# Cross attention in 32-row tiles of four masked heads, with a gathering matmul per unit

**Trace summary.** One profiled execution on the slowest core, in us unless ns is written; L12 is line 12 of the kernel. 1 busy time (PEld: TensorE's weight loads), 2 busy tenths in 40 slices (PEclk: granted clock), 3 DMA queues, 4 the chain that ended last, 5 costly groups with the idle time before them and its releaser, 6 DMA issues.

```text
span 101.1 us, 2503 instructions; the slowest of 8 cores (97.4 to 101.1 us)
## 1 busy us (share of the span) xinstructions
PE 73.7 (73%) x923; PEld 55.2 (55%) x924; DVE 73.7 (73%) x233; ACT 57.3 (57%) x158; POOL 28.8 (28%) x63
## 2 busy tenths in 40 slices
PE   5926998994980749846879329956999989765660
PEld 5915465783950627434628229946787765452330
DVE  4762325699999999999496304986699879978851
ACT  5063468985670357994007977046989897433510
POOL 3320000000000300000075001907898757548210
PEclk9995569999999999995579965599999999998555
DMA  1599159409858600000000000000000000000000
GB/s 40 172 119 159 54 160 315 155 5 277 268 80 274 199 9 6 3 6 0 0 0 3 0 0 0 0 0 6 0 0 0 0 0 3 6 0 0 0 26 26
DMA packets 4691, 6.00 MB, mean 59 GB/s; under 512 B 1432, under 2 KB 3624, under 8 KB 4520
## 3 DMA queue, kind: packets, MB, share of 16 engines
q1 hardware_dynamic: 4680, 5.85, 22.2%
HBM read 5.57 MB, written 0.28 MB: 58 GB/s over the span
## 4 chain that ended last, share of the span: by engine, by line
DVE 39%; PE 27%; ACT 15%; issue 6%; POOL 5%; DMA 3%; SPq 2%; DVEq 0%; POOLq 0%; ACTq 0%
PE ps L350 7%; PE ps L507 4%; ACT pb L714 4%; DVE yt L1035 4%; DVE pr_s L1026 4%; PE ps L357 3%; DMA lay_s<-in_lay 3%; DVE DG L932 3%; PE ps L521 2%; PE ps L535 2%; POOL pb L821 2%; DVE gh L939 2%; ACT feat L627 2%; DVE KQ L922 2%; ACT Qx L613 2%
## 5 line engine op out<-in xcount | busy, mean ns | idle before, releaser
L714 ACT ACTIVATE pb<-ps,mx 128x128 f32<-128x128 f32 x32 | 11.3, 378 | 3.8 <-DVE mx L1171 3.8
L350 PE MATMUL ps<-xT,wqk_s 128*128 128x256 f32 x32 | 10.8, 486 | 2.4 <-ACT xT L618 2.0
L922 DVE SCALAR_TENSOR_TENSOR KQ<-feat 128x512 f32<-128x512 f32 x8 | 5.5, 691 | 7.5 <-ACT feat L627 7.5
L627 ACT ACTIVATE feat<-ps 128x512 f32<-128x512 f32 x16 | 8.4, 593 | 3.3 <-PE ps L350 3.3
L357 PE MATMUL ps<-ones 128*128 128x128 f32 x48 | 9.5, 370 | 1.0 <-DVE ones L908 1.0
L507 PE MATMUL ps<-Kx,Qx 128*128 128x128 f32 x64 | 9.0, 288 | 1.7 <-ACT pb L714 1.5
L350 PEld LDWEIGHTS ps<-xT,wqk_s 128*128 128x128 f32 x32 | 7.1, 241 | 5.3 <-ACT xT L618 2.2
L357 PEld LDWEIGHTS ps<-ones 128*128 128x128 f32 x48 | 9.0, 283 | 1.3 <-DVE ones L908 1.0
L507 PEld LDWEIGHTS ps<-Kx,Qx 128*128 128x128 f32 x64 | 8.2, 203 | 2.3 <-issue 2.3
L821 POOL TENSOR_TENSOR pb<-pb,rden 128x512 f32<-128x512 f32 x7 | 7.9, 1124 | 5.1 <-DVE rden L1176 4.9
L800 POOL TENSOR_TENSOR xs<-xs,rows 128x128 f32<-128x128 f32 x2 | 0.9, 474 | 27.9 <-DMA rows<-in_xbo 27.9
(11 more groups left out here) (147 smaller groups left out, 174.3 us busy)
## 6 DMA issues: line engine op xcount, KB each, us to landing
ctx_s<-in_ctxT SPq DMA_DIRECT2D x1, 1024.0 KB, 7.9
fw_f<-in_fw SPq DMA_DIRECT2D x1, 768.0 KB, 10.6
wqk_s<-in_wqk SPq DMA_DIRECT2D x2, 256.0 KB, 4.0
wqk_s<-in_wqk SPq DMA_DIRECT2D x1, 512.0 KB, 8.2
wv_s<-in_wv SPq DMA_DIRECT2D x1, 512.0 KB, 12.3
wo_s<-in_wo SPq DMA_DIRECT2D x1, 512.0 KB, 5.6
tri_s<-in_tri SPq DMA_DIRECT2D x2, 128.0 KB, 10.4
xw_s<-in_xw SPq DMA_DIRECT2D x1, 256.0 KB, 7.8
```

Source lines behind the costliest of these rows:

```text
L350: mm = nc.tensor.matmul(p_qk[:, u % 2, TOK * a:TOK * a + TOK], wqk_s[:, u, a, :], xT[:, :], start=True, stop=True)
L627: nc.scalar.activation(dst[:, u % 2, :].rearrange("p (b a t) -> p a b t", a=2, t=T), src, function).then_inc(done, 1)
L714: last = nc.scalar.activation(pb[:, u % 2, i, :], p_s[:, u % 2, P * i:P * i + P], ACT.Exp, bias=mx[:, u % 2, i:i + 1], scale=-1.0, accum_o ...
L922: nc.vector.scalar_tensor_tensor(out=KQ[:, u // PC, :, SLOTS[u % PC]].rearrange("p b a t -> p b (a t)"), in0=ex[:, u % 2, :].rearrange("p ...
```

**Timings so far.**

| what | us |
|---|---|
| time, median of 3 runs (lowest, highest) | 102.65 (102.04, 102.83) |
| the profiled execution's own time | 102.9 |
| its span, slowest of 8 cores (97.4 to 101.1) | 101.1 |
| PE busy, PEld busy | 73.7, 55.2 |
| DVE busy | 73.7 |
| ACT busy | 57.3 |
| POOL busy | 28.8 |

**Task.**

```python
x = x + _L0_attn_ref(_layernorm(x), L0_attn_w_qkvb, L0_attn_w_o, L0_attn_ln_g, L0_attn_ln_b)
x = x + _L0_xattn_ref(_layernorm(x), ctx_1024, mask, fside, WQ_w, WQ_b, WK_w, WK_b, WV_w, WV_b, WO_w, WO_b)
x = x + _L0_ffn_ref(_layernorm(x), L0_ffn_w_gate, L0_ffn_w_up, L0_ffn_w_down)

def _L0_xattn_ref(x, kv, mask, attn_bias, ...):      # x, kv (16, 128, 128), 16 heads of 8
    Q = (x @ WQ_w.T + WQ_b).reshape(b, sq, H, DK).transpose(0, 2, 1, 3)
    K = (kv @ WK_w.T + WK_b).reshape(b, sk, H, DK).transpose(0, 2, 1, 3)
    V = (kv @ WV_w.T + WV_b).reshape(b, sk, H, DK).transpose(0, 2, 1, 3)
    T = jnp.einsum('bhqd,bhkd->bhqk', Q, K) / math.sqrt(DK)
    T = T + attn_bias[:, None, :, :]
    m2 = jnp.einsum('bi,bj->bij', mask, mask)
    T = jnp.where(m2[:, None, :, :] == 0, -1000000000.0, T)
    out = jnp.einsum('bhqk,bhkd->bhqd', softmax(T), V).transpose(0, 2, 1, 3).reshape(b, sq, E)
    return out @ WO_w.T + WO_b
```

**Change tried.** The cross attention is laid out anew. A score matmul now takes a tile of 32 array rows (four heads of 8) and writes 64 rows (four masked copies of the query by 16 sequences) of scores; a unit is one group of four heads in one half of the batches. The masked copies come from four query matmuls per tile with zero-padded weights. The side input is no longer a matmul operand: VectorE adds it, multiplies by the row mask and takes the smallest in one instruction per 128 keys. The sum of the exponentials comes from a column of ones beside the values, and the division is folded into picking the own heads. One matmul per unit gathers the four masked copies, and VectorE turns the result in 32x32 blocks, once per tile. The context projections, their copies and the mean of the weights stand earlier, GpSimd works out the weights' scale, the rounded weights are clipped in bf16, and matmuls on ones stand in several waits of TensorE. Part of the input and output transfers are issued by ScalarE. The diff, cut to its core:

```diff
+        p_x1T = [ps[:, 2 + j, 0:P] for j in range(TILES)]
+        p_q = [[ps[:, 4 + 2 * j + n, 0:2 * P] for n in range(2)] for j in range(TILES)]
+        p_s = [ps[:, k, :] for k in range(4)]
+        p_pt = [ps[:, k, :] for k in (4, 5)]
+        p_pv = ps[:, 6, 0:CT * VW].rearrange("p (i f) -> p i f", i=CT)
+        p_oT = ps[:, 7, 0:P]
...
+            act.dma_start(xs[:, 1, :], x[1]).then_inc(x_in[1], 16)
+            act.dma_start(id_s[:, :], ident).then_inc(id_in, 16)
...
+            for n in range(2):
+                context_keys(n)
+                context_values(n)
+            pe.wait_ge(wsum_ready, 3)
+            produced(nc.tensor.matmul(take(("wmean",))[:, 0:3], ones[:, :], wsum[:, :], start=True, stop=True), ("wmean",))
+            for n in range(2, 4):
+                context_keys(n)
+                context_values(n)
...
+                keep_warm((2, 6)[c], 1)
...
-            pe.wait_ge(wsum_ready, 3)
-            produced(nc.tensor.matmul(take(("wmean",))[:, 0:3], ones[:, :], wsum[:, :], start=True, stop=True), ("wmean",))
...
+            keep_warm(16, 1)
+            drained(pe, ("wmean",))
+            for n in range(2, 4):
+                drained(pe, ("xk", n))
+                drained(pe, ("xv", n))
+            pe.wait_ge(wq_ready, 2)
             for j in range(TILES):
                 pe.wait_ge(x1n_ready, j + 1)
-                nc.tensor.transpose(p_x1T, x1n[:, j, :], id_s[:, :]).then_inc(x1T_full, 1)
-                keep_warm(WARM)
+                nc.tensor.transpose(p_x1T[j], x1n[:, j, :], id_s[:, :]).then_inc(x1T_full, 1)
+                if j == 0:
+                    keep_warm(WARM, 1)
+            for j in range(TILES):
                 pe.wait_ge(x1T_ready, j + 1)
-                if j >= 1:
-                    pe.wait_ge(qraw_ready, j)
...
+                for h in range(HG):
+                    mm = nc.tensor.matmul(p_q[j][h // 2][:, P * (h % 2):P * (h % 2) + P], wq_s[:, P * h:P * h + P],
+                                          x1T[:, P * j:P * j + P], start=True, stop=True)
+                    if h % 2 == 1:
+                        mm.then_inc(xq_full, 1)
+            keep_warm(WARM, 1)
+            def scores(p):
+                u = 2 * p
+                if p == 0:
+                    pe.wait_ge(qx_act, TILES)
+                    pe.wait_ge(qx_dve, TILES)
+                if p >= 2:
+                    pe.wait_ge(s_ready, u - 2)
+                j = u // GH
+                for i in range(CT):
+                    for k in range(T2):
+                        for n in range(2):
+                            g, t = u % GH + n, CT * j + i + TP * k
+                            r = slice(32 * g, 32 * g + 32)
+                            mm = nc.tensor.matmul(p_s[(u + n) % 4][64 * k:64 * k + 64, NB * i:NB * i + NB],
+                                                  Qx[r, t].rearrange("p h b -> p (h b)"), Kx[r, t, :], start=True, stop=True)
                 mm.then_inc(s_full, 1)
             def turn_probs(u):
-                if u < UNITS - 1:
-                    pe.wait_ge(pn_pool, u + 1)
-                else:
-                    pe.wait_ge(pn_dve, 1)
+                pe.wait_ge(p_ready, u + 1)
                 if u >= 2:
                     pe.wait_ge(pt_ready, u - 1)
-                for i in range(4):
-                    mm = nc.tensor.transpose(p_pt[:, u % 2, P * i:P * i + P], pb[:, u % 2, i, :], id_s[:, :])
+                for i in range(CT):
+                    mm = nc.tensor.transpose(p_pt[u % 2][:, P * i:P * i + P], pb[:, u % 2, i, :], id_s[:, :])
                 mm.then_inc(pt_full, 1)
             def weigh_values(u):
                 pe.wait_ge(pt_ready, u + 1)
-                if u % 2 == 0:
-                    drained(pe, ("xv", u // 2))
                 if u == 0:
-                    drained(pe, ("xk", 3))
-                if u >= 2:
...
+                    pe.wait_ge(vx_ones, 1)
+                if u >= 1:
+                    pe.wait_ge(om_ready, u)
+                j, g = u // GH, u % GH
+                for i in range(CT):
+                    for k in range(T2):
+                        mm = nc.tensor.matmul(p_pv[64 * k:64 * k + 64, i, :], pt[:, u % 2, i, 64 * k:64 * k + 64],
+                                              Vx[:, CT * j + i + TP * k, g, :], start=True, stop=True)
                 mm.then_inc(pv_full, 1)
+            def gather_heads(u):
+                pe.wait_ge(om_ready, u + 1)
+                if u == 0:
+                    pe.wait_ge(rsel_ready, 1)
+                if u == GH:
+                    pe.wait_ge(o2T_ready, 1)
+                g = u % GH
+                nc.tensor.matmul(p_oT[32 * g:32 * g + 32], rsel[:, :, :].rearrange("p k b -> p (k b)"),
+                                 om[:, u % 2].rearrange("p i h d -> p (i h d)"), start=True, stop=True).then_inc(oT_full, 1)
...
-            for i in range(UNITS + 3):
-                if i < UNITS:
...
+            scores(0)
+            scores(1)
+            keep_warm(4 * WARM, 7)
+            for u in range(UNITS):
+                turn_probs(u)
+                if u in (1, 3):
+                    scores(u // 2 + 2)
+                if u >= 1:
+                    weigh_values(u - 1)
+                if u >= 2:
+                    gather_heads(u - 2)
+                if u == GH + 1:
+                    begin_cross(0)
+                if u == GH + 2:
                     project_cross(0)
+            begin_cross(1)
+            weigh_values(UNITS - 1)
+            gather_heads(UNITS - 2)
             turn_rows(0)
+            gather_heads(UNITS - 1)
             gate_up(0)
             project_cross(1)
-            keep_warm(2 * WARM, 1)
+            keep_warm(2 * WARM, 7)
...
             def copy_keys(n):
                 filled(act, ("xk", n))
-                for e in range(2):
-                    r = slice(64 * e, 64 * e + 64)
...
+                freed(nc.scalar.activation(Kx[:, 4 * n:4 * n + 4, :].rearrange("p t k -> p (t k)"), bank(("xk", n)),
+                                           ACT.Identity, bias=xc_s[:, 1:2]), ("xk", n))
             def copy_context_values(n):
                 filled(act, ("xv", n))
-                freed(nc.scalar.activation(Vx[:, 4 * n:4 * n + 4, :].rearrange("p t f -> p (t f)"),
-                                           bank(("xv", n)), ACT.Copy), ("xv", n))
+                freed(nc.scalar.activation(Vx[:, 4 * n:4 * n + 4].rearrange("p t g f -> p (t g) f")[:, :, 0:VW - 1],
+                                           bank(("xv", n)).rearrange("p (a f) -> p a f", f=VW - 1), ACT.Copy), ("xv", n))
...
-            act.wait_ge(rows_in, 64)
-            copy_keys(0)
...
             act.wait_ge(fw_in, 16)
             for k in range(3):
                 nc.scalar.activation(fw_b[:, k, :], fw_f[:, k, :], ACT.Abs, accum_out=wsum[:, k:k + 1]).then_inc(wsum_ready, 1)
+            act.wait_ge(rows_in, 64)
+            for n in range(2):
+                copy_keys(n)
+                copy_context_values(n)
+            filled(act, ("wmean",))
+            freed(nc.scalar.activation(wraw[:, :], bank(("wmean",))[:, 0:3], ACT.Copy, scale=1.0 / (FF * D)), ("wmean",))
+            act.wait_ge(ones_set, 1)
+            nc.scalar.activation(bv[:, :], ones[:, :], ACT.Identity, scale=xc_s[:, 2:3]).then_inc(bv_ready, 1)
+            for n in range(2, 4):
+                copy_keys(n)
+                copy_context_values(n)
             act.wait_ge(wsc_ready, 1)
             act.wait_ge(wsum_ready, 3)
             act.wait_ge(const_set, 4)
             for k in range(3):
                 nc.scalar.activation(fw_f[:, k, :], fw_f[:, k, :], ACT.Identity, bias=round_s[:, 0:1],
-                                     scale=wsc[:, k:k + 1]).then_inc(fw_rounded, 1)
-            for k in range(3):
...
+                                     scale=wsc[:, k:k + 1]).then_inc(fw_scaled, 1)
+            act.wait_ge(fw_scaled, 3)
+            nc.scalar.activation(fw_b[:, :, :].rearrange("p k n -> p (k n)"), fw_f[:, :, :].rearrange("p k n -> p (k n)"),
+                                 ACT.Copy, bias=-ROUND).then_inc(fw_rounded, 1)
             for j in range(TILES):
                 act.wait_ge(x1T_full, j + 1)
-                nc.scalar.activation(x1T[:, P * j:P * j + P], p_x1T, ACT.Copy).then_inc(x1T_ready, 1)
-            copy_keys(3)
-            act.wait_ge(ones_set, 1)
-            nc.scalar.activation(bv[:, :], ones[:, :], ACT.Identity, scale=xc_s[:, 2:3]).then_inc(bv_ready, 1)
+                nc.scalar.activation(x1T[:, P * j:P * j + P], p_x1T[j], ACT.Copy).then_inc(x1T_ready, 1)
+            for j in range(TILES):
+                act.wait_ge(xq_full, 2 * j + 1)
+                act.wait_ge(qb_ready, 1)
+                for h in range(2):
+                    last = nc.scalar.activation(Qx[:, :, h, G8 * j:G8 * j + G8],
+                                                p_q[j][0][:, P * h:P * h + P].rearrange("p (b t) -> p t b", t=T),
```

(159 more changed lines are left out.)

266 lines of the change are left out of this document (71 added, 195 removed).

**After the run.** Slower: a run takes 3.5% more time than it did.

| | before | after |
|---|---|---|
| time, median of 6 runs each (lowest, highest), us | 102.82 (102.04, 103.09) | 106.61 (106.07, 108.29) |
| ratio, with its 95% interval | | 1.035 (1.029 to 1.040) |
| span of the slowest core in the profiled execution, us | 101.1 | 104.6 (core 4) |
| first scores, mean of the 8 cores, us from the start | 63.4 | 56.8 |
| first scores to the end of the second half's projection, mean of the 8 cores, us | 24.4 | 32.3 |

The change is slower by 3.5%. The scores do start earlier. The time is lost behind them, in the eight units. The profiled execution after took 106.42 us. In some executions a few cores run at a lower granted clock than the others and the time is longer, in this profiled one those of one die; the ratios leave such executions out, and what is told here of the kernel after holds on all eight of its cores.

What follows compares the result with a forecast made beforehand. Bounds named: ScalarE's path before the first scores, then eight units taking 24.2 us. The sum was 102.65 - 4.5 - 3.9 = 94.2 us; predicted 94.0, 8 times in 10 between 90.5 and 98.0.

Steps and rivals of the forecast that it cites:

- copies, rounding, ones and a query product would leave the path ahead of the first scores: Before the first scores: about 4.0 us and 2.56 us of ones go, query matmuls add 1.7, copies and clip 0.8; net 4.5.
- the score tiles of 32 rows and 64 columns run four at once: In the units' scores: four small tiles should run at once on the array, 256 records in 4.8 us at 273 ns each.
- VectorE's fused addition and minimum costs about one pass of 0.31 us: In each unit: four 128-column VectorE passes with a minimum, each about the 0.31 us of the statistics pass.
- The named way to the slow side: Fused add and minimum costs 0.9 us, VectorE 4.4 us a unit, kernel 112 us; slower by over 1% given 0.04.
- ScalarE's reads of its accumulator go, 7.0 us busy: In the units: the accumulator reads, 7.0 us, were to disappear.
- a unit takes 2.1 us and the eight with fill and drain 20.3 us: From first scores to projected second half: 2.1 us a unit, 20.3 us with fill and drain, a gain of 3.9.
- The 3.5 us for fill and drain: Allowance of 3.5 us added to the eight units' loop time, within the 20.3 us forecast for them.
- the tail stays: The kernel's tail was forecast to stay as it was, with no gain or loss counted.

**Why the prediction was wrong.**

**The main cause.** In the eight units TensorE ran at a granted clock of 0.50 for about 20 us on all eight cores, on the slowest from about 70 us until they ended. From the first scores to the end of the second half's projection the units took 32.3 us in the mean where they took 24.4 before. With 17 whole-array matmuls on ones put into the waits of the units, and nothing else changed, the clock stayed at 1.00 on all eight cores of the profiled execution, the units took 26.2 us, and four runs took 99.7 to 103.6 us instead of 106.1 to 108.3 (the two fastest 0.972 of the kernel before, 0.957 to 0.986). That the clock is lost here, and not given back, is thus shown as the cause of the slowdown.

**Why it is lost, and why it isn't won back.** While the units run fast, TensorE waits in each for VectorE and ScalarE, at times for 1.3 us. In the changed kernel the clock fell on all eight cores at or within 2.2 us behind the first such wait. With that wait filled by 14 whole-array matmuls on ones, it fell behind the next one on one core of eight only, and the kernel before kept 1.00 behind waits of 1.52 to 2.02 us on all eight. So the waits matter, as filling them shows, but the length of one wait does not decide the fall. In the kernel before, matmuls on the whole array stood on both sides of the wait; that the thinner work around it makes the difference is likely, and not shown: small ones in the waits held the clock too, on all eight cores of one execution. Once the clock is low TensorE is the slowest engine, its records show 5.00 us busy in 5 us, and yet the clock stays at 0.50. With the clock already low, 16 matmuls on ones on the whole array brought it back on all eight cores; 16 on 32 rows and 32 columns, 7.03 us of them without a gap, on none. The kernel before had a low stretch in front of its units (0.50 from 60 to 65 us on its slowest core); ones and scores, all on 128 rows and 128 columns, ran when the clock rose again, and its units then held 1.00. The Trainium skill, "TensorE: Matmul & The Clock Gate", section "The HAM clock gate (the "warmup" mystery)", says that the array is throttled by default and that activity releases it. That the clock rose with the whole-array burst agrees; taken as busy time of TensorE it does not hold here, as the burst on small tiles shows, and there the measurement decides. Which trait of the units' own work keeps the clock down, the 32-row scores, the values of 33 columns, the transposes or the weight loads between them, wasn't separated.

**Step by step.**

- That copies, rounding, ones and a query product would leave the path ahead of the first scores, net 4.5 us: right in the mean of the cores. From the end of the solve to the first scores it fell from 15.6 to 10.8 us, by 4.8 us; from slowest core to slowest core by 2.9 (16.4 to 13.4). The first scores came 6.5 us earlier in the mean (63.4 to 56.8), because the solve also ended 1.7 us earlier, which wasn't forecast; from slowest core to slowest core they came 5.4 us earlier.
- That the score tiles of 32 rows and 64 columns run four at once: right. The scores of two units, 16 matmuls, took 1.10 us at full clock, where a unit of before took four matmuls and 1.13 us. The Trainium skill, "TensorE: Matmul & The Clock Gate", section "Part 3: Packing small matmuls — row/col tiling", says that matmuls on different tiles of the array run concurrently; the trace agrees.
- That VectorE's fused addition and minimum costs about one pass of 0.31 us: right, 0.27 from one to the next. The named way to the slow side, three times that pass, did not happen.
- That ScalarE's reads of its accumulator go, 7.0 us busy: they went and gave little, as they lay under the exponentials. These start 0.34 to 0.35 us apart with the reads (core 0 of the kernel before) and about 0.30 without (eight in 2.44 us on core 4 after, one of them 0.39), so some 1.6 us at most over all 32; their input also lies elsewhere now, in SBUF instead of PSUM.
- That a unit takes 2.1 us and the eight with fill and drain 20.3 us: this step failed, in two parts. It took a full clock for granted, and with the clock low a unit took 3.48 us. And 2.1 was too little at full clock as well: a unit took 2.62 us on a core that held the clock, both with a burst of ones ahead of the fourth unit and with ones in all the waits. Two units go round one loop of side addition 1.1, exponentials 1.28, transposes 0.66, values 0.66 and own heads 0.7 us, 4.4 in all; signals between them and the scores or projections that stand in TensorE's queue make it 5.2. The 3.5 us for fill and drain had no row behind them. Of the 12.0 us by which the stage missed 20.3, 6.1 are the clock (32.3 for 26.2) and 5.9 stand at full clock too. So even with the clock held the stage isn't shorter than the 24.4 of before, and the kernel with ones in its waits, at 99.7 us and more, is still above the forecast range of 90.5 to 98.0.
- That the tail stays: right, 10.2 us for 10.0.
- Not foreseen: on the slowest core 5.0 us lie between the end of the solve and the end of the attention products, where 2.0 lay before, because context products and ones come first in TensorE's order. In the mean of the cores VectorE waits 2.1 us for these products, 1.2 before, and 1.2 in the changed kernel without its ones. That kernel took 108.4 us all the same: its clock was at 0.50 nearly from the first scores on and its units took 35.0 us.

From slowest core to slowest core: 5.4 us gained ahead of the scores, 8.2 lost in the units (32.6 for 24.4), 0.2 in the tail, 0.5 behind VectorE's last instruction: 3.5 us more span, and 3.8 us more time.

**What to carry to other kernels.**

A layout that does the same work on less of the array saves TensorE time only as long as the clock is held; price a stage at both clocks, and look at whether anything in it would win the clock back once it is lost. Add up the loop that two units go round, signals and queued matmuls included, before taking a time per unit: here that was 2.62 us and not 2.1, whatever the clock did to it. Read a busy TensorE together with its granted clock: the units that were 5.00 us busy in 5 us at 0.50 had waits in them at 1.00. Ones helped in the waits of the units; on the whole array they also bring a lost clock back, which small ones did not. Ahead of products whose input is about to be ready they delay the path on the cores that run late.

**What the runs showed of the hardware.**

The granted clock had two lasting courses in the same instructions of the units: held at 1.00 on seven cores of eight for over 12 us without ones among them (behind one burst of 14 whole-array matmuls), and held at 0.50 for 20 to 35 us in the changed kernel with and without its ones, TensorE busy nearly throughout. Falls came in waits of 1.3 us and more or up to 2.2 us behind them, but not with every such wait: 4 us behind a burst of whole-array matmuls a wait of 1.30 or 1.31 us was followed by a fall on one core of eight, in each of two kernels, and waits of 1.52 to 2.02 us in the kernel before on none. In the middle of the units only whole-array matmuls brought the clock back (16 of them, 4.75 to 6.3 us, on eight cores of eight), and 7.03 us of matmuls on 32 rows and 32 columns did on none.
